# Eight cores, four graph layers: epsilon on diagonal copies, adjacency tiles split for rounded products in layers 1 and 2

## Chip, cores and metric

One Trainium2 chip, 8 cores. Each core computes one of the eight graphs of the batch with the same program and without talk between cores. The time is the device time of the slowest core, in microseconds (us); the number given for a kernel is the median of its runs.

## What is computed

Per graph there are N = 1024 nodes of D = 128 features and a dense 1024x1024 adjacency matrix in f32. Four layers follow each other, each on a normed copy of x and added back to x (the reference, cut to what matters):

```python
h = maximum(layernorm(x), 0); x = x + L0(h, adj, ...)   # and so for L1, L2, L3
# L0: agg = epsilon * x + adj @ x ; h = agg @ W1 + b1 (H = 512)
#     out = silu(rmsnorm(h) * rms_weight) @ W2 + b2
# L1: h = layer_norm(x) * gamma + beta ; agg = adj @ h
#     out = x + relu(agg @ W_rel + b_rel + h @ W_root)
# L2: out = adj @ (x @ weight) + bias
# L3: A = (adj != 0); five steps:
#     m = h @ weight[l]; agg = A^T @ m; h = gru_cell(agg, h, w_ih, w_hh, b_ih, b_hh)
#     out = h * mask
```

## The kernel before

**Tiles.** The 1024 nodes are KT = 8 tiles of 128; the result of a gather (adj @ x) is held in two PSUM banks of 128x512, GATHER[0] and GATHER[1], one for each half c of the nodes. `adj_raw[:, c, m, :]` is the 128x512 tile of the transposed adjacency for half c and source tile m; "cols c m" on SyncE's queue loads it (256 KB). "rows t" loads 128 full rows of adj (512 KB) into `rows`, four buffers, from which `edge` on VectorE makes the fp8 tile `edges[:, t, :]` of ones and zeros that the GRU steps use. Norms go in four parts p of two tiles each.

**Engines and order.** There is no loop at run time. Each engine runs a list written out by hand (SP_ORDER, PE_ORDER, ACT_ORDER, DVE_ORDER, POOL_ORDER); a step "gather 0 1 2" calls the function `gather(0, 1, 2)`, which issues its waits on semaphores and its instructions. An engine runs its list strictly in order, so a step that waits holds all that stand behind it.

**Products.** A layer's gather, `gather(layer, c, q)` at L446, multiplies the two tiles of part q, each an f32 128x512 product with `adj_raw` (L457). Other products are split: an operand is rounded to fp32r ("hi", by ScalarE's Copy), the rest is the difference ("lo", by VectorE or GpSimd), and three rounded passes hi*hi, lo*hi, hi*lo make one product (`product`, L403 to L411). A turn (L415) transposes 128x128 tiles against the identity.

**Layer 0.** `eps_h` (L438) adds epsilon times x as products of the x tiles with epsilon's identity (`eps_ident`, made on VectorE at L859 after a broadcast load of epsilon). `spread` (L424) makes the 128 equal rows of b1, rms_weight and of gamma, beta and the bias of layer 2 out of one line each, with f32 products over a matrix of ones; ScalarE copies them out (L813, L817, L821). Then per tile t: b1 and mlp1 (three banks in turn), `square` on ScalarE, `msq` and `rms` on GpSimd, `rms` on VectorE (L954, writes `hid`), `silu` on ScalarE, hidT (turn and split), and per pair of tiles mlp2 (L502 to L506), its bias (ScalarE L737), its turn and x1 (VectorE L968).

**Layer 1.** Two norms behind each other (stats 1, stats 2), `centre` (L921) and `affine` (L929) on VectorE make `inner`, the input of the gather; `power` on GpSimd (L1100) makes 1/sqrt of variances. Then root, conv (product), conv relu on ScalarE (L750), convT. "fold" multiplies the GRU weights of a step together (L563). **Layer 2.** scale 3 (L912), relu3 on ScalarE (L699) write `cb`, the gather's input; conv 2 multiplies by the layer's weight. **GRU steps.** agg s a c (L583) gathers with fp8 edges; rh, zh, hn, r, z, in are gate products; hT turns the new state.

## Time and profile before

| what | us |
|---|---|
| median of the runs (lowest, highest) | 175.82 (175.71, 176.03) |
| the profiled execution, device time | 176.71 |
| its span on core 6, the slowest | 174.9 |
| spans of the eight cores | 173.1 to 174.9 |
| TensorE busy in the span | 164.3 |
| VectorE, ScalarE, GpSimd busy | 104.0, 76.8, 61.0 |

The span runs from the first to the last instruction of a core; the device time has a little more at both ends. PE is TensorE, PEld its weight loads, DVE VectorE, ACT ScalarE, POOL GpSimd, SP SyncE; SPq is the queue of SyncE that issues loads. Busy times are unions over the records of an engine, and records of PE overlap, so a record of PE is longer than the pace at which they follow each other.

### The profile page before, as it was taken

The page shows a single profiled execution, that of the slowest core. Times are in us where ns is not written, and L with a number is a line of the kernel's source. Part 1 is how long each engine was busy: PE and PEld are TensorE (multiplying, and loading weights), DVE is VectorE, ACT ScalarE, POOL GpSimd, SP SyncE. Part 2 cuts the span into 40 slices and gives each one's busy share as a digit, 9 for nine tenths or more (in the row PEclk, how much of TensorE's full clock was granted, in tenths as well). Part 3 has the DMA queues.
Part 4 walks back from the last instruction along what each step waited for, and adds up shares of the span by engine and source line. Part 5 has one row for each costly group of instructions (what it writes and reads, how often), then busy time and mean ns, then how long its engine had stood idle before and what let it go on. Part 6 is the DMA issues. An engine that isn't in the chain of part 4 may idle for free.

```text
span 174.9 us, 2294 instructions; the slowest of 8 cores (173.1 to 174.9 us)
## 1 busy us (share of the span) xinstructions
PE 164.3 (94%) x732; PEld 105.7 (60%) x732; DVE 104.0 (59%) x279; ACT 76.8 (44%) x145; POOL 61.0 (35%) x87
## 2 busy tenths in 40 slices
PE   6999699998899999999999999999999999999941
PEld 6945274887744555446665765685578548665830
DVE  3702215689899678958771683376247635733694
ACT  2234337798536222310513851465156316531850
POOL 1404016234339012742344274036406612560220
PEclk9999999999999999999999999999999999999997
DMA  5779999700000340000000000000000000000003
GB/s 150 200 217 279 315 350 329 268 31 2 4 0 0 120 120 0 4 0 0 4 0 0 0 0 4 0 0 0 0 0 0 4 0 0 4 4 0 0 3 117
DMA packets 5056, 11.04 MB, mean 63 GB/s; under 512 B 818, under 2 KB 1203, under 8 KB 5044
## 3 DMA queue, kind: packets, MB, share of 16 engines
q1 hardware_dynamic: 4896, 10.89, 19.8%
q8 instruction: 6, 0.10, 0.2%
q10 hardware_dynamic: 148, 0.01, 0.1%
q14 instruction: 6, 0.05, 0.1%
HBM read 10.37 MB, written 0.52 MB: 62 GB/s over the span
## 4 chain that ended last, share of the span: by engine, by line
PE 72%; DVE 7%; SPq 6%; DMA 5%; ACT 3%; POOL 2%; issue 2%; DVEq 0%; ACTq 0%
PE bank L583 20%; PE bank L457 19%; PE bank L411 6%; PE bank L415 5%; DMA adj_raw<-in_adjT 5%; PE bank L407 5%; PE bank L408 5%; SPq L374 4%; DVE gru_work L1030 2%; POOL h_lo L1151 1%; DVE gru_work L1023 1%; PE bank L563 1%; DVE gru_work L1015 1%; SPq L395 1%; ACT gru_work L801 1%
## 5 line engine op out<-in xcount | busy, mean ns | idle before, releaser
L457 PE MATMUL bank<-adj_raw,cb 128*128 128x512 f32 x64 | 28.7, 596 | 1.5 <-DMA adj_raw<-in_adjT 1.3
L1100 POOL TENSOR_TENSOR rstd<-vareps,neghalf 128x2 f32<-128x2 f32 x20 | 14.5, 732 | 36.1 <-DVE vareps L896 18.8
L1134 POOL TENSOR_TENSOR gru_work<-gru_work,h 128x512 f32<-128x512 f32 x10 | 12.9, 1286 | 33.7 <-ACT gru_work L789 33.7
L457 PEld LDWEIGHTS bank<-adj_raw,cb 128*128 128x128 f32 x64 | 11.8, 190 | 15.3 <-issue 11.7
L583 PE MATMUL bank<-edges,gn_hi 128*128 128x512 fp8e4 x80 | 20.6, 380 | 0.2
L583 PE MATMUL bank<-edges,gn_lo 128*128 128x512 fp8e4 x80 | 20.5, 379 | 0.0
L1005 DVE SCALAR_TENSOR_TENSOR s_lo<-bank,s_hi 128x512 fp32r<-128x512 f32 x10 | 6.9, 692 | 18.6 <-ACT s_hi L769 18.6
L457 PE MATMUL bank<-adj_raw,h 128*128 128x512 f32 x32 | 14.7, 592 | 0.0
L769 ACT ACTIVATE s_hi<-bank 128x512 fp32r<-128x512 f32 x10 | 6.0, 598 | 17.6 <-PE bank L583 17.6
L407 PE MATMUL bank<-h_hi,w_hi 128*128 128x512 f32 x32 | 13.7, 427 | 0.0
L583 PEld LDWEIGHTS bank<-edges,gn_lo 128*128 128x128 f16 x80 | 7.8, 98 | 9.4
L411 PE MATMUL bank<-h_lo,w_hi 128*128 128x512 f32 x32 | 12.8, 399 | 0.4 <-POOL h_lo L1151 0.4
L1151 POOL TENSOR_TENSOR h_lo<-h,h_hi 128x512 fp32r<-128x512 f32 x10 | 12.8, 1280 | 0.8
L407 PE MATMUL bank<-s_hi,w_hi 128*128 128x512 f32 x30 | 12.8, 428 | 0.0
L583 PEld LDWEIGHTS bank<-edges,gn_hi 128*128 128x128 f16 x80 | 7.3, 98 | 9.2 <-issue 1.6
L1148 POOL TENSOR_SCALAR h_hi<-h 128x512 fp32r<-128x512 f32 x10 | 6.2, 621 | 18.3 <-DVE h L1038 12.3
L408 PE MATMUL bank<-h_hi,w_lo 128*128 128x512 f32 x32 | 12.5, 391 | 0.0
L703 ACT ACTIVATE ag_hi<-bank 128x512 fp32r<-128x512 f32 x6 | 3.6, 597 | 19.4 <-PE bank L457 19.4
L411 PE MATMUL bank<-s_lo,w_hi 128*128 128x512 f32 x30 | 11.8, 392 | 0.0
L408 PE MATMUL bank<-s_hi,w_lo 128*128 128x512 f32 x30 | 11.7, 390 | 0.0
L1030 DVE TENSOR_TENSOR gru_work<-gru_work 128x512 f32<-128x512 f32 (+1 forms) x11 | 8.0, 731 | 6.1 <-ACT gru_work L801 6.0
L941 DVE TENSOR_TENSOR ag_lo<-bank,ag_hi 128x512 fp32r<-128x512 f32 x6 | 4.2, 692 | 10.2 <-ACT ag_hi L703 10.0
(131 smaller groups left out, 329.4 us busy)
## 6 DMA issues: line engine op xcount, KB each, us to landing
adj_raw<-in_adjT SPq DMA_DIRECT2D x16, 256.0 KB, 9.4
rows<-in_adj SPq DMA_DIRECT2D x8, 512.0 KB, 10.6
gru_work<-in_weights SPq DMA_DIRECT2D x1, 704.0 KB, 14.3
xb<-in_x SPq DMA_DIRECT2D x2, 256.0 KB, 4.5
gru_work<-in_weights SPq DMA_DIRECT2D x2, 256.0 KB, 9.5
out<-xb SPq DMA_DIRECT2D x1, 256.0 KB, 2.0
out<-xb SPq DMA_DIRECT2D x2, 128.0 KB, 1.9
gru_work<-in_weights SPq DMA_DIRECT2D x1, 192.0 KB, 10.7
```

Source lines behind the costliest of these rows:

```text
L374: sp.dma_start(adj_raw[:, c, m, :], adjT[m * P:(m + 1) * P, half(c)]).then_inc(adj_in[c * KT + m], 16)
L407: pe.matmul(ps, wh, mh, start=start, stop=False)
L408: pe.matmul(ps, wl, mh, start=False, stop=False)
L411: return pe.matmul(ps, wh, ml, start=False, stop=stop)
L415: last = pe.transpose(ps[:, j * P:(j + 1) * P], source, ident[:, :])
L457: last = pe.matmul(GATHER[c][:, :], (cb, inner, cb)[layer][:, m, :], adj_raw[:, c, m, :], start=(m == 0), stop=(m == KT - 1))
L583: last = pe.matmul(P_S[c][:, :], piece[:, m, :], edges[:, m, half(c)], start=(a == 0 and m == 0 and piece is gn_hi), stop=(a == 1 and m == ...
L1005: dve.scalar_tensor_tensor(s_lo[:, half(c)], P_S[c][:, :], 1.0 / STATE_SCALE, s_hi[:, half(c)].bitcast(F32), ALU.mult, ALU.subtract).then_ ...
L1030: dve.tensor_tensor(rows_of, rows_of, r_t[:, c, within(q)], ALU.mult).then_inc(new_part_done, 1)
L1100: pool.tensor_tensor(rstd[j][:, ts], vareps[j][:, ts], neghalf[:, ts], ALU.pow).then_inc(rstd_done[j], 1)
L1134: pool.tensor_tensor(z_t[:, c, :], z_t[:, c, :], h[:, half(c)], ALU.mult).then_inc(old_part_done, 1)
L1151: pool.tensor_tensor(h_lo[:, half(c)], h[:, half(c)], h_hi[:, half(c)].bitcast(F32), ALU.subtract).then_inc(h_lo_done, 1)
```

## The change

It does these things:
- Epsilon is loaded as one of 20 columns that now stand in the same rows as x (`x_and_cols`). The eight 128x128 tiles on the diagonal of adjT are copied with epsilon added to their diagonal (`diagonal`, VectorE, "eps m"); in layer 0 a half's diagonal tiles are multiplied beside the diagonal from `adj_raw` (`around_diagonal`) and on it from the copies (`gather_diagonal`, "diag c"). Layer 0 stays in f32.
- All 16 tiles of `adj_raw` are split into `adjT_hi` (ScalarE, "adj c m") and `adjT_lo` (VectorE for half 0, GpSimd for half 1), and so are the inputs of layers 1 and 2 ("input layer p": hi on ScalarE, lo on GpSimd). The gathers of layers 1 and 2 are three rounded passes.
- `hid` now lies in `adj_raw`'s half 0, and `rows` in half 1: rms t waits for adj_lo of half 0, rows 0 to 3 wait for the second gather of layer 0 and for adj_lo of half 1.
- The spreads are gone: b1 is loaded into two rows of a zeroed tile (ACT's queue), `share` holds ones, and rms_weight and the affine lines come as broadcast loads on SyncE's queue ("broadcast 0", "broadcast 1").
- The orders of all engines are written anew, those of the GRU steps too.

The diff, cut to its core:

```diff
 SP_ORDER = [
-    "x 0, cols 0 0, x 1, cols 0 1, cols 0 2, cols 0 3, cols 0 4, cols 0 5, weights 0, cols 0 6",
-    "cols 0 7, cols 1 0, weights 1, columns, cols 1 1, cols 1 2, cols 1 3, cols 1 4, rows 0, cols 1 5",
-    "cols 1 6, cols 1 7, weights 2, rows 1, rows 2, rows 3, weights 3, rows 4, rows 5, rows 6, rows 7",
-    "store 0, store 1 0, store 1 1",
+    "x 0, x 1, cols 0 0, cols 0 1, cols 0 2, cols 0 3, cols 0 4, cols 0 5, weights 0, cols 0 6",
+    "cols 0 7, cols 1 0, cols 1 1, cols 1 2, cols 1 3, broadcast 0, cols 1 4, cols 1 5, cols 1 6",
+    "cols 1 7, weights 1, weights 2, broadcast 1, weights 3, rows 0, rows 1, rows 2, rows 3, rows 4",
+    "rows 5, rows 6, rows 7, store 0, store 1 0, store 1 1",
...
 PE_ORDER = [
-    "warm 14, more 8, spread 0, spread 1, spread 2, gather 0 0 0, gather 0 0 1, eps 0 0, eps 0 1",
-    "gather 0 0 2, gather 0 0 3, gather 0 1 0, eps 1 0, b1 0, b1 1, eps 1 1, b1 2, mlp1 0, mlp1 1",
-    "mlp1 2, gather 0 1 1, gather 0 1 2, gather 0 1 3, b1 3, hidT 0, hidT 1, mlp1 3, b1 4, mlp1 4",
-    "b1 5, mlp1 5, mlp2 0, hidT 2, hidT 3, mlpT 0, b1 6, mlp1 6, b1 7, hidT 4, mlp1 7, hidT 5, mlp2 1",
-    "mlpT 1, mlp2 2, hidT 6, hidT 7, mlpT 2, mlp2 3, gather 1 0 0, mlpT 3, gather 1 1 0, fold 0",
-    "gather 1 0 1, yT 0, gather 1 1 1, gather 1 0 2, gather 1 0 3, yT 1, root 0, conv 1 0",
-    "gather 1 1 2, convT 0, gather 1 1 3, fold 1, root 1, conv 1 1, fold 2, convT 1, gather 2 1 0",
-    "gather 2 0 0, gather 2 0 1, gather 2 0 2, gather 2 0 3, gather 2 1 1, conv 2 0, gather 2 1 2",
-    "gather 2 1 3, fold 3, fold 4, h0T 0, conv 2 1, agg 0 0 0, agg 0 0 1, zh 0 0, rh 0 0, hn 0 0",
-    "h0T 1, agg 0 1 0, agg 0 1 1, r 0 0, z 0 0, in 0 0, rh 0 1, r 0 1, zh 0 1, hn 0 1, z 0 1, in 0 1",
-    "hT 0 0, rh 1 0, hn 1 0, agg 1 0 1, hT 0 1, agg 1 0 0, agg 1 1 0, agg 1 1 1, r 1 0, zh 1 0, z 1 0",
...
+    "warm 24, b1 0, b1 1, b1 2, gather 0 0 0, gather 0 0 1, gather 0 0 2, diag 0, gather 0 0 3",
+    "gather 0 1 0, mlp1 0, gather 0 1 1, mlp1 1, mlp1 2, b1 3, mlp1 3, gather 0 1 2, diag 1",
+    "gather 0 1 3, b1 4, b1 5, hidT 0, hidT 1, mlp1 4, mlp1 5, mlp2 0, hidT 2, hidT 3, mlpT 0, b1 6",
+    "b1 7, mlp1 6, mlp1 7, hidT 4, hidT 5, mlp2 1, mlp2 2, mlpT 1, hidT 6, mlpT 2, hidT 7, mlp2 3",
+    "mlpT 3, gather 1 1 0, fold 0, gather 1 0 0, yT 0, fold 1, gather 1 0 1, gather 1 1 1",
+    "gather 1 0 2, gather 1 0 3, yT 1, root 0, conv 1 0, gather 1 1 2, convT 0, gather 1 1 3, root 1",
+    "fold 2, conv 1 1, convT 1, fold 3, gather 2 1 0, gather 2 0 0, gather 2 0 1, gather 2 0 2",
+    "gather 2 0 3, gather 2 1 1, conv 2 0, gather 2 1 2, gather 2 1 3, fold 4, conv 2 1, h0T 0",
+    "agg 0 0 0, agg 0 0 1, rh 0 0, zh 0 0, hn 0 0, h0T 1, agg 0 1 0, agg 0 1 1, r 0 0, z 0 0, in 0 0",
+    "rh 0 1, r 0 1, zh 0 1, z 0 1, hn 0 1, hT 0 0, in 0 1, agg 1 0 0, hn 1 0, agg 1 0 1, hT 0 1",
+    "zh 1 0, rh 1 0, agg 1 1 0, agg 1 1 1, r 1 0, z 1 0, in 1 0, rh 1 1, in 1 1, hn 1 1, r 1 1",
...
 ACT_ORDER = [
-    "lines, table 0, epsilon, norm 0 0, bias, norm 0 1, norm 0 2, weights 0, norm 0 3, gather 0 0",
-    "rmsrows, affine, square 0, square 1, square 2, weights 1, silu 0, silu 1, weights 2, silu 2",
-    "gather 0 1, hidT 0, hidT 1, square 3, square 4, square 5, silu 3, mlp2 0, hidT 2, hidT 3, silu 4",
-    "square 6, silu 5, hidT 4, square 7, hidT 5, norm 1 0, mlp2 1, silu 6, silu 7, mlp2 2, hidT 6",
-    "hidT 7, norm 1 1, mlp2 3, norm 1 2, norm 1 3, weights 3, fold 0, yT 0, table 1, gather 1 0, yT 1",
-    "relu 0, gather 1 1, relu 1, relu3 0, relu3 1, relu3 2, fold 1, fold 2, relu3 3, gather 2 0",
...
+    "b1, table 0, bias, norm 0 0, norm 0 1, adj 0 0, norm 0 2, adj 0 1, norm 0 3, adj 0 2, adj 0 3",
+    "adj 0 4, weights 0, adj 0 5, gather 0 0, adj 0 6, adj 0 7, adj 1 0, square 0, adj 1 1, adj 1 2",
+    "square 1, square 2, square 3, silu 0, weights 1, silu 1, weights 2, silu 2, gather 0 1, hidT 0",
+    "hidT 1, square 4, square 5, silu 3, mlp2 0, hidT 2, hidT 3, silu 4, silu 5, square 6, hidT 4",
+    "hidT 5, square 7, norm 1 0, mlp2 1, mlp2 2, silu 6, silu 7, hidT 6, hidT 7, adj 1 3, norm 1 1",
+    "adj 1 4, weights 3, mlp2 3, input 1 0, norm 1 2, adj 1 5, adj 1 6, input 1 1, norm 1 3, adj 1 7",
+    "yT 0, fold 0, input 1 2, input 1 3, table 1, fold 1, gather 1 0, yT 1, relu 0, gather 1 1",
+    "relu 1, relu3 0, input 2 0, relu3 1, input 2 1, fold 2, fold 3, relu3 2, input 2 2, relu3 3",
...
 DVE_ORDER = [
...
-    "var 1 1, veps 2 0, veps 1 1, hidT 6, hidT 7, affine 0, x1 2, stats 2 1, stats 1 2, var 2 1",
-    "var 1 2, veps 1 2, veps 2 1, centre 1, x1 3, affine 1, stats 1 3, stats 2 2, var 1 3, var 2 2",
-    "veps 1 3, veps 2 2, centre 2, stats 2 3, var 2 3, affine 2, veps 2 3, biases, centre 3, affine 3",
-    "edge 2, skip 0, skip 1, yT 0, gather 1 0, edge 3, yT 1, skip 2, skip 3, conv 1 0, stats 3 0",
-    "var 3 0, fold 0, veps 3 0, gather 1 1, conv 1 1, scale 3 0, stats 3 1, var 3 1, veps 3 1",
-    "conv 1 2, conv 1 3, scale 3 1, stats 3 2, var 3 2, veps 3 2, stats 3 3, var 3 3, veps 3 3",
-    "scale 3 2, scale 3 3, edge 4, edge 5, fold 1, fold 2, gather 2 0, edge 6, edge 7, conv 2 0",
...
-    "h 4 1 0, zn 4 1 1, h 4 1 1, hT 4 1 0, hT 4 1 1",
+    "setup, share, stats 0 0, var 0 0, stats 0 1, veps 0 0, var 0 1, bias, veps 0 1, stats 0 2",
+    "var 0 2, veps 0 2, stats 0 3, var 0 3, veps 0 3, eps 0, eps 1, eps 2, eps 3, adj 0, adj 1, adj 2",
+    "weights, gather 0 0, adj 3, adj 4, adj 5, adj 6, rms 0, eps 4, eps 5, eps 6, eps 7, adj 7, rms 1",
+    "rms 2, rms 3, gather 0 1, hidT 0, hidT 1, rms 4, rms 5, hidT 2, x1 0, hidT 3, stats 1 0, var 1 0",
+    "veps 1 0, hidT 4, hidT 5, rms 6, stats 2 0, rms 7, x1 1, var 2 0, stats 1 1, centre 0, veps 2 0",
+    "var 1 1, hidT 6, veps 1 1, hidT 7, affine 0, x1 2, stats 2 1, stats 1 2, var 2 1, var 1 2, x1 3",
+    "veps 1 2, veps 2 1, centre 1, stats 1 3, affine 1, stats 2 2, var 1 3, var 2 2, veps 1 3",
+    "veps 2 2, centre 2, stats 2 3, var 2 3, veps 2 3, affine 2, centre 3, affine 3, edge 0, edge 1",
+    "skip 0, fold 0, yT 0, gather 1 0, skip 1, skip 2, skip 3, yT 1, conv 1 0, conv 1 1, stats 3 0",
+    "stats 3 1, var 3 0, gather 1 1, veps 3 0, var 3 1, veps 3 1, biases, scale 3 0, scale 3 1",
+    "conv 1 2, conv 1 3, stats 3 2, var 3 2, veps 3 2, stats 3 3, var 3 3, veps 3 3, scale 3 2",
+    "scale 3 3, edge 2, edge 3, edge 4, fold 1, fold 2, edge 5, fold 3, gather 2 0, edge 6, conv 2 0",
+    "stats 4 0, conv 2 1, stats 4 1, var 4 0, var 4 1, veps 4 0, veps 4 1, edge 7, gather 2 1",
...
+    "zn 4 1 0, zn 4 1 1, h 4 1 0, h 4 1 1, hT 4 1 0, hT 4 1 1",
...
 POOL_ORDER = [
-    "ident, power 0 0, power 0 1, power 0 2, power 0 3, msq 0, rms 0, msq 1, rms 1, msq 2, rms 2",
-    "weights 1, msq 3, rms 3, msq 4, rms 4, msq 5, rms 5, msq 6, rms 6, msq 7, rms 7, power 1 0",
-    "power 2 0, weights 2, power 2 1, power 2 2, power 1 1, power 1 2, power 2 3, weights 3",
...
+    "ident, power 0 0, power 0 1, power 0 2, power 0 3, msq 0, rms 0, adj 0, msq 1, rms 1, msq 2",
+    "msq 3, rms 2, rms 3, adj 1, weights 1, weights 2, msq 4, rms 4, msq 5, rms 5, msq 6, rms 6",
+    "msq 7, rms 7, adj 2, power 1 0, power 2 0, adj 3, adj 4, input 1 0, power 2 1, input 1 1",
+    "power 2 2, power 1 1, power 1 2, power 2 3, input 1 2, input 1 3, adj 5, adj 6, power 1 3, adj 7",
+    "weights 3, power 3 0, power 3 1, input 2 0, input 2 1, power 3 2, power 3 3, input 2 2",
+    "input 2 3, bl2 0, bl2 1, bl2 2, bl2 3, power 4 0, power 4 1, split 0 0, power 4 2, power 4 3",
...
+        x_and_cols = sb("x_and_cols", [P, C + KT * D], F32)
+        cols = x_and_cols[:, 0:C]
+        xb = x_and_cols[:, C:].rearrange("p (t d) -> p t d", d=D)
...
+        hid = adj_raw[:, 0, :, :]
+        rows = adj_raw[:, 1, :, :].rearrange("p (t a) n -> p t (a n)", a=2)
...
+                else:
+                    sp.wait_ge(ag_done[0][1], 1)
+                    sp.wait_ge(adj_lo_done[1], 2 * t + 2)
...
+            def gather_diagonal(c):
+
+                pe.wait_ge(diagonal_done, (c + 1) * TC)
+                pe.wait_ge(normed[0], (c + 1) * TC)
+                for j in range(TC):
+                    m = c * TC + j
+                    pe.matmul(GATHER[c][:, j * P:(j + 1) * P], cb[:, m, :], diagonal[:, m, :],
+                              start=False, stop=False)
+
+            def around_diagonal(c, m):
+
+                j = m % TC
+                pieces = [slice(0, j * P), slice((j + 1) * P, CH)]
+                for piece in pieces:
+                    if piece.start < piece.stop:
+                        last = pe.matmul(GATHER[c][:, piece], cb[:, m, :], adj_raw[:, c, m, piece],
+                                         start=(m == 0), stop=(m == KT - 1))
+                return last
 
             def gather(layer, c, q):
-                if layer == 2:
-                    pe.wait_ge(relu_done, q + 1)
-                else:
-                    pe.wait_ge(normed[(0, 2)[layer]], q + 1)
                 if layer and q == 0:
                     pe.wait_ge(ag_lo_done[layer - 1][c], 1)
-                for m in part_tiles(q):
-                    if layer == 0:
+                if layer:
+                    pe.wait_ge(fn_hi_done[layer], q + 1)
+                    if layer == 1:
+                        pe.wait_ge(adj_hi_done[c], 2 * q + 2)
+                    for m in part_tiles(q):
+                        pe.matmul(GATHER[c][:, :], fn_hi[layer][:, m, :], adjT_hi[:, c, m, :],
+                                  start=(m == 0), stop=False)
+                    pe.wait_ge(fn_lo_done[layer], q + 1)
+                    for m in part_tiles(q):
+                        pe.matmul(GATHER[c][:, :], fn_lo[layer][:, m, :], adjT_hi[:, c, m, :],
+                                  start=False, stop=False)
+                    if layer == 1:
+                        pe.wait_ge(adj_lo_done[c], 2 * q + 2)
+                    for m in part_tiles(q):
+                        last = pe.matmul(GATHER[c][:, :], fn_hi[layer][:, m, :], adjT_lo[:, c, m, :],
+                                         start=False, stop=(m == KT - 1))
+                else:
+                    for m in part_tiles(q):
+                        pe.wait_ge(normed[0], m + 1)
                         pe.wait_ge(adj_in[c * KT + m], 16)
-                    last = pe.matmul(GATHER[c][:, :], (cb, inner, cb)[layer][:, m, :], adj_raw[:, c, m, :],
-                                     start=(m == 0), stop=(m == KT - 1))
+                        if m // TC == c:
+                            last = around_diagonal(c, m)
+                        else:
+                            last = pe.matmul(GATHER[c][:, :], cb[:, m, :], adj_raw[:, c, m, :],
+                                             start=(m == 0), stop=(m == KT - 1))
...
+            def adj_hi(c, m):
+                act.wait_ge(adj_in[c * KT + m], 16)
+                act.activation(adjT_hi[:, c, m, :], adj_raw[:, c, m, :], ACT.Copy
+                               ).then_inc(adj_hi_done[c], 1)
+
...
+            def input_hi(layer, p):
+                if layer == 1:
+                    act.wait_ge(normed[2], p + 1)
+                else:
+                    act.wait_ge(relu_done, p + 1)
+                    act.wait_ge(mlp_done, PARTS)
+                src = (None, inner, cb)[layer]
+                act.activation(fn_hi[layer][:, part(p), :], src[:, part(p), :], ACT.Copy
+                               ).then_inc(fn_hi_done[layer], 1)
...
+            def add_epsilon(m):
+                c, j = divmod(m, TC)
+                dve.wait_ge(adj_in[c * KT + m], 16)
+                if m == 0:
+                    dve.wait_ge(ident_done, 2)
+                    dve.wait_ge(x_in[0], 16)
+                dve.scalar_tensor_tensor(diagonal[:, m, :], ident[:, :], col(EPSC),
+                                         adj_raw[:, c, m, j * P:(j + 1) * P], ALU.mult, ALU.add
+                                         ).then_inc(diagonal_done, 1)
...
+            def adj_lo(m):
+                dve.wait_ge(adj_hi_done[0], m + 1)
+                dve.tensor_tensor(adjT_lo[:, 0, m, :], adj_raw[:, 0, m, :],
+                                  adjT_hi[:, 0, m, :].bitcast(F32), ALU.subtract
+                                  ).then_inc(adj_lo_done[0], 1)
...
+                dve.wait_ge(adj_lo_done[0], t + 1)
...
+            def input_lo(layer, p):
+                pool.wait_ge(fn_hi_done[layer], p + 1)
+                pool.tensor_tensor(fn_lo[layer][:, part(p), :], (None, inner, cb)[layer][:, part(p), :],
+                                   fn_hi[layer][:, part(p), :].bitcast(F32), ALU.subtract
+                                   ).then_inc(fn_lo_done[layer], 1)
...
+            def adj_lo(m):
+                pool.wait_ge(adj_hi_done[1], m + 1)
+                pool.tensor_tensor(adjT_lo[:, 1, m, :], adj_raw[:, 1, m, :],
+                                   adjT_hi[:, 1, m, :].bitcast(F32), ALU.subtract
+                                   ).then_inc(adj_lo_done[1], 1)
```

## Rows read from the trace of the kernel before

**Rows 1.** The page, part 1: busy us (share of the span) and instructions.
```profile
PE 164.3 (94%) x732; PEld 105.7 (60%) x732; DVE 104.0 (59%) x279; ACT 76.8 (44%) x145; POOL 61.0 (35%) x87
```

**Rows 2.** Stages: stretch, length, busy (records) of PE, PEld, DVE, ACT, POOL; clock, DMA, GB/s.
```profile
0.00:21.30 21.30, 18.33 (x77) 12.17 (x77) 7.26 (x34) 7.37 (x15) 4.23 (x14) 1.00 0.80 230
...
34.70:47.40 12.70, 11.48 (x88) 10.35 (x87) 11.51 (x36) 10.20 (x24) 5.28 (x11) 1.00 0.04 15
47.40:68.40 21.00, 20.87 (x71) 11.19 (x70) 17.26 (x72) 8.11 (x16) 6.56 (x9) 1.00 0.17 50
68.40:86.50 18.10, 18.10 (x66) 9.75 (x65) 14.23 (x44) 4.92 (x11) 7.97 (x14) 1.00 0.01 2
86.50:168.00 81.50, 80.90 (x380) 52.74 (x378) 43.60 (x74) 36.36 (x58) 31.43 (x31) 1.00 0.00 1
```

**Rows 3.** The same view for two other stretches.
```profile
38.70:58.70 20.00, 18.82 (x91) 12.37 (x91) 18.30 (x77) 11.34 (x27) 9.37 (x14) 1.00 0.04 7
10.00:31.20 21.20, 19.75 (x64) 10.55 (x63) 6.29 (x13) 9.28 (x22) 5.34 (x11) 1.00 0.97 309
```

**Rows 4.** The chain in order of time: start us, us, what.
```profile
47.55 1.72 PE bank L457 x4
...
60.06 0.23 PE bank L411
```

**Rows 5.** Issue of cols 1 1; landings of cols 0 7, 1 1, 1 7, rows 7; core 0.
```profile
11.83 0.67 SPq L374 DMA_DIRECT2D adj_raw<-in_adjT  x1
...
L374 SPq DMA_DIRECT2D adj_raw<-in_adjT x1: 717/717/717, 9.0 to 9.0; - x1
DMA to landing us min/median/max: 7.5/7.5/7.5
...
DMA to landing us min/median/max: 9.4/9.4/9.4
...
L374 SPq DMA_DIRECT2D adj_raw<-in_adjT x1: 569/569/569, 17.5 to 17.5; - x1
DMA to landing us min/median/max: 10.5/10.5/10.5
...
DMA to landing us min/median/max: 3.5/3.5/3.5
...
core 0: 173.1 us, clock 0.987
```

**Rows 6.** Timeline: start us, us, what: first gather, its rounding on ACT, mlp2 0.
```profile
10.77 3.61 PE L457 MATMUL bank<-adj_raw,cb 128*128 128x512 f32 x8
...
19.15 0.60 ACT L703 ACTIVATE ag_hi<-bank 128x512 fp32r<-128x512 f32 x1 [2.50 <-PE bank L457]
...
34.68 0.28 PE L502 MATMUL bank<-h_hi,w_hi 128*128 128x256 f32 x1
```

**Rows 7.** Timeline: durations of a rounding, an input's ACT pass, differences, rms, a power.
```profile
15.27 0.61 ACT L826 ACTIVATE w_hi<-gru_work 128x512 fp32r<-128x512 f32 x1
...
67.59 0.41 ACT L699 ACTIVATE cb<-cb 128x256 f32<-128x256 f32 x1
...
20.39 0.68 DVE L1061 TENSOR_TENSOR w_lo<-gru_work,w_hi 128x512 fp32r<-128x512 f32 x1
...
34.66 0.75 DVE L954 SCALAR_TENSOR_TENSOR hid<-bank,rrms,rms_b 128x512 f32<-128x512 f32 x1 [0.84 <-POOL rrms L1114]
...
28.20 1.28 POOL L1120 TENSOR_TENSOR w_lo<-gru_work,w_hi 128x512 fp32r<-128x512 f32 x1
...
41.49 0.70 POOL L1100 TENSOR_TENSOR rstd<-vareps,neghalf 128x2 f32<-128x2 f32 x1
```

**Rows 8.** Timeline, 53 to 58 us: affine 2 and 3 on DVE, weights 3 on POOL.
```profile
53.12 0.58 DVE L929 SCALAR_TENSOR_TENSOR h<-h,rstd,affine_b 128x128 f32<-128x128 f32 x2
...
54.68 1.34 DVE L929 SCALAR_TENSOR_TENSOR h<-h,rstd,affine_b 128x128 f32<-128x128 f32 x2
...
54.61 0.99 POOL L1120 TENSOR_TENSOR w_lo<-gru_work,w_hi 128x384 fp32r<-128x384 f32 x1
```

153 lines of the change are left out of this document (62 added, 91 removed), and 49 rows, old and new, of tables (ACT_ORDER, DVE_ORDER, PE_ORDER, POOL_ORDER).

## The prediction, made before the changed kernel ran

> **What bounds the kernel now.** I read four views of core 6, the slowest. The page's busy times come first: TensorE (PE) is busy 94% of the span [rows 1]. So what counts is PE's work plus PE's few holes. The stretches say where the holes are [rows 2]: 18.33 of the first 21.30 us are busy, 11.48 of 12.70 in the MLP, 20.87 of 21.00 in layer 1, all 18.10 of layer 2, and 80.90 of 81.50 in the five GRU steps. The other engines average well under that, but VectorE (DVE) has 18.30 of 20.00 us busy around the inputs of layer 1 [rows 3]; that is the place where a cover can run out. The chain in order of time gives the pace of PE, which the overlapped durations of single records hide: four records (two f32 products of 128x512) take 1.72 us, so one f32 product is 0.86 us; a rounded pass of the same size is 0.23 us [rows 4]. I price an f32 product of 128 columns at a quarter, 0.22 us. Last, the start: the only long hole before 31 us ends with a column tile, cols 1 1, issued at 11.83 and landing 9.4 us later [rows 5]. It is queued behind weights 1 and the 128 rows of columns [rows 5]. Core 0 needs 1.8 us less than core 6 for the same program [rows 5]; the time goes by a core on which the loads are late.
>
> The span is 174.9 us in an execution that the device timed at 176.71; the median of the runs is 175.82. I make the sum against the span and take the difference off the median.
>
> **The change, part by part.** Times are those of core 6, end to end of each stage.
>
> *Stage A, to the start of the first mlp2 (34.68 before [rows 6]).* Out: three f32 spreads over ones (PE has them ahead of its first gather at 10.77 [rows 6]), the eight products with epsilon's matrix (8 x 0.22 = 1.8 us; half of them beside the loads), ACT's two row copies. In: epsilon sits on the diagonal copies. Where a tile m lies on its half's diagonal, the 512 columns become 384 beside it and 128 with the copy. At f32's price by columns this part costs nothing beyond what it replaces. Warm products go from 22 to 24, ahead of the loads. Eight additions of epsilon on DVE (a quarter of a plane, at most 0.3 as an estimate from 0.68) and eight differences at 0.68 [rows 7] make 7.8 us, on an engine with 6.29 us busy of 21.2 [rows 3]; ACT gets eleven roundings of 0.61 [rows 7] = 6.7 us beside 9.28 busy of 21.2 [rows 3]. Both fit if their order follows the landings. b1 now comes as two small loads, and both ACT (bias ahead of norm 0 0) and DVE (bias ahead of veps 0 1) stand behind it. The spread of before waited for such small loads too; without its 2.4 us and with ACT's and DVE's steps of b1 in the way, the first gather can start near 10.0, and then runs at the pace of the columns. The last tile of the first half, cols 0 7, landed at 9.0 + 7.5 = 16.5 [rows 5]. PE ends the first half at 18.0 (before: 19.15 [rows 6]).
> Then the queue: weights 1, columns and rows 0 leave it ahead of cols 1 7, and one 256 KB broadcast enters. That is 0.5 MB less; at the 309 GB/s of [rows 3] it is 1.6 us: cols 1 7 at 26.4 instead of 17.5 + 10.5 = 28.0 [rows 5]. The late wait is now double: the second diagonal needs eps 7 on DVE, which needs cols 1 7; behind it in DVE's order stand adj 7, rms 1, 2, 3 and the low part of the gather. With cols 1 7 at 26.4: eps 26.8, adj 27.5, three rms at 0.75 [rows 7] end at 29.8; PE finishes the gather at 29.0 (mlp1 3 already in it), ACT rounds it by 30.0, DVE's low part comes at 30.7, mlp1 4 and 5 end at 31.8, where mlp2 0 starts. **-2.9 us.** From below: DVE's chain alone with a landing 1 us later gives -1.9; from above, with cols 1 7 at 24.5, PE's own work gives -4.4.
>
> *Stage B, to the end of mlp2 3 (47.55).* Same work, another order (b1 6 and b1 7 stand together, mlp2 2 goes ahead of hidT 6). Before it has 1.22 us of holes [rows 2]. Walking the hid chain square, msq, rms, silu, turn through the new orders, I end at 44.0, **-0.6**; bounds 0 and -1.2. Two roundings for layer 1 are put between hidT 7 and the bias of mlp2 3; that is paid in C.
>
> *Stage C, layer 1 to its second turn (68.4).* Sixteen f32 products of 0.86 become 48 passes of 0.228: 16 x (0.86 - 0.684) = -2.8 us. New stalls: mlpT 3 now comes directly behind mlp2 3, and its bias on ACT waits behind adj 1 3, norm 1 1, adj 1 4 and weights 3: PE idle 44.0 to 45.3, +1.3; before, the first gather lay there, from 47.55 on [rows 4]. The first gather's input needs one more ACT pass (0.41 [rows 7]) and a POOL difference (above the 0.70 of a power it can hardly be, nor above 0.99 for 128x384 [rows 8]; I take 0.7, in line with 0.99 and the 1.28 of 128x512 [rows 7]): +0.5. POOL gets six differences of 1.28 and four of 0.7 beside eight powers of 0.7 [rows 7] and weights 3 (1.0 [rows 8]): 7.7 + 2.8 + 5.6 + 1.0 = 17.1 us between 38.7 and 59, 85% busy where it was 9.37 of 20.00 [rows 3]. My walk has adj 7 of POOL ready at 57.7 and PE wanting it at 60.6, so it is hidden with 2.9 us to spare. A late conv relu adds +0.4. Sum -2.8 + 2.2 = **-0.6**.
>
> Now the cover. The row shows that DVE and POOL are not free of each other: affine 3 took 1.34 us for its two instructions while POOL made a difference of 0.99; affine 2 took 0.58 beside powers only [rows 8]. So 1.34 - 0.58 = +0.76 for one meeting. In stage C ten planes on POOL meet centre, affine and skip on a DVE that is 92% busy. The lower bound is 0 (all meetings in slack), the upper ten times 0.76 = 7.6 us; only those of the first input, and a part of the later ones, reach PE, since its gathers have 1 to 2 us of slack. I take **+1.0**, nearest to one full meeting and some rest.
> The Trainium skill, SBUF — State Buffer, section Who interferes with whom, says that a DVE instruction with two SBUF inputs contends with a GpSimd instruction that reads SBUF, and that the later fully blocks. The 1.34 us agree with that; by that rule alone, with each of the ten meetings on PE's path, the time would come out as in the slower rival below.
>
> *Stage D, layer 2 to the first GRU gather (86.5).* Again -2.8 us. Stalls: the low part of tiles 4 and 5 through relu, ACT and POOL about +0.5; conv 2 1 now has only fold 4 between it and the last gather, so the rounding of the sum (0.6 and 0.7) shows as +0.7 less what fold 4 hides; scale 4 has moved behind the gather's low part, +0.2. Gates of rows: rows 0 to 3 now wait for POOL's adj 1, 3, 5, 7 on SP's queue; behind them stand rows 4 to 7 and the stores. A lone row tile lands in 3.5 us [rows 5], so edge 7 is ready near 78, before the 81 at which the GRU needs four of them. Sum -2.8 + 1.1 = **-1.7**, bounds -0.5 and -2.8.
>
> *Stage E, GRU and tail.* No work changes; the order does. PE had 0.60 us of holes in 81.5 [rows 2], so it can gain at most 0.6 in the steps; one turn or gather put too early in each of four steps would cost 0.2 to 0.4 each. I take 0, bounds -0.6 and +1.0. The tail's four half instructions of DVE change places: 0, bounds -0.3 and +0.4.
>
> Sum: -2.9 - 0.6 - 0.6 + 1.0 - 1.7 = **-4.8 us**: span 170.1, median 175.8 - 4.8 = **171.0**.
>
> **The rivals.** *Covers fail (POOL and DVE bound layer 1).* POOL is 85% and DVE 92% busy; two more full meetings and a late relu chain in layer 2 take 2.0 us more: 173.0. For it: [rows 3, 8]. Against: PE's slack. Chance 0.20. *Columns come early.* Without epsilon's 128 tiny rows the first column tiles land sooner, PE is packed from 10 us, and the new orders close the GRU's holes: stage A -4.2, C without a meeting -0.4, E -0.4: 168.8. For it: PE's 3.0 us of holes before 21.3 [rows 2], and core 0's span [rows 5]. Chance 0.15. *The clock falls while PE waits for columns between 10 and 16 us.* Then f32 products at 1.2 GHz would take 1.72 for some time; four of them cost 3.4: 174.4. Against: the granted clock stood at 1.00 (2.4 GHz) through the first 21.3 us with 3.0 idle [rows 2]. Chance 0.04. *Slower:* POOL as the bound of gather 1 1 3. Its low products want all eight differences; if every POOL plane blocks or waits for a DVE instruction of 0.7, and so do the powers queued behind, 18 instructions x 0.7 = 12.6 us put adj 7 at 70.3 instead of 57.7. It passes PE's slack of 2.9 us, and is slower than before from 7.7 us of delay on; at 12.6 the result is 180.7. Chance 0.03. *The passes are not as cheap, or the change does nothing:* they are the same shapes as the gates' 0.23; 0.01 for no difference.
>
> **How the numbers follow.** Forecast 0.57 (169.5 to 172.2), covers fail 0.20, early 0.15, clock 0.04, slower 0.03, no difference 0.01. The range 168.6 to 173.4 takes in the forecast and most of its two neighbours. A difference of 0.2% is about what a measurement of this kernel tells from none; all cases but the last two are faster by more: 0.96, 0.01 same, 0.03 slower.
>
> **What would show it.** Right: mlp2 0 starts near 32, the layer 1 turn ends near 65, the first GRU gather starts near 81.5, and from there 88 us to the end. Gathers of layers 1 and 2 as 96 rounded records at 0.23 us of pace. Wrong: PE waiting for POOL's adjT_lo or fn_lo by more than 2 us; waiting for diagonal or ag_hi after 29 us; a granted clock under 1.00 before 20 us; GRU over 89 us.

## The result and the profile after

| | before | after |
|---|---|---|
| median of the runs, us (lowest, highest; runs) | 175.93 (175.71, 176.49; 4) | 178.18 (177.81, 178.46; 4) |
| ratio, 95% interval | | 1.0122 (1.0089 to 1.0154) |
| span of the slowest core, of a middle core | 174.9, 173.6 | 176.0, 175.4 |
| TensorE, VectorE, ScalarE, GpSimd busy | 164.3, 104.0, 76.8, 61.0 | 159.3, 115.3, 87.5, 80.4 |

The change makes the kernel 2.25 us slower; 171.0 was forecast. In some executions cores of one die show a lower granted clock and take longer; those are in no ratio of this document. TensorE's busy time is 5.0 us shorter, as the page's first part says (it answers to [rows 1]), and its idle time in the span has grown by more than that, from 10.6 to 16.7 us:

```profile
PE 159.3 (91%) x770; PEld 110.3 (63%) x770; DVE 115.3 (65%) x292; ACT 87.5 (50%) x167; POOL 80.4 (46%) x103
```

The stretches of core 7, the slowest, in the columns of [rows 2], cut at the times where the stages of the kernel before began and ended. There PE was busy for 11.48, 20.87, 18.10 and 80.90 us of the last four. Now:

```profile
0.00:21.30 21.30, 19.27 (x92) 14.18 (x93) 11.88 (x43) 12.93 (x26) 5.14 (x17) 1.00 0.89 221
21.30:34.70 13.40, 12.32 (x71) 9.70 (x70) 8.36 (x15) 9.52 (x23) 8.84 (x14) 1.00 0.58 186
34.70:47.40 12.70, 9.42 (x67) 7.88 (x65) 11.81 (x39) 9.76 (x24) 7.31 (x10) 1.00 0.08 19
47.40:68.40 21.00, 18.89 (x83) 13.64 (x82) 20.31 (x70) 10.79 (x23) 13.09 (x16) 1.00 0.36 113
68.40:86.50 18.10, 16.09 (x79) 12.26 (x79) 13.53 (x44) 5.41 (x12) 12.05 (x16) 1.00 0.19 62
86.50:168.00 81.50, 81.10 (x376) 51.39 (x375) 44.28 (x74) 37.01 (x58) 32.68 (x31) 1.00 0.00 1
```

PE idles 3.28 us of the third stretch, 2.11 of the fourth, 2.01 of the fifth. VectorE is busy for 20.31 of 21.00 us, where it was 17.26; GpSimd has doubled, 6.56 to 13.09. PE's timeline names the longer holes, in brackets at the end of a row (length, then who ended it; "issue" where the profile shows nobody):

```profile
31.57 0.28 PE L527 MATMUL bank<-h_hi,w_hi 128*128 128x256 f32 x1
...
40.94 0.66 PE L430 MATMUL bank<-ident,adj_raw 128*128 128x128 f32 x4 [0.86 <-ACT adj_raw L756]
...
43.02 0.36 PE L527 MATMUL bank<-s_hi,w_hi 128*128 128x256 f32 x1 [0.78 <-ACT s_hi L762]
...
45.33 0.44 PE L430 MATMUL bank<-ident,cb 128*128 128x128 f32 x2 [0.65 <-ACT cb L776]
46.75 0.70 PE L465 MATMUL bank<-adjT_hi,fn_hi 128*128 128x512 f32 x2 [0.99 <-issue]
...
53.05 0.62 PE L465 MATMUL bank<-adjT_hi,fn_hi 128*128 128x512 f32 x2
53.50 0.62 PE L469 MATMUL bank<-adjT_hi,fn_lo 128*128 128x512 f32 x2
53.95 0.62 PE L474 MATMUL bank<-adjT_lo,fn_hi 128*128 128x512 f32 x2
...
66.00 0.50 PE L426 MATMUL bank<-ag_lo,w_hi 128*128 128x512 f32 x1 [0.49 <-DVE ag_lo L983]
67.28 0.66 PE L430 MATMUL bank<-ident,adj_raw 128*128 128x128 f32 x4 [0.78 <-ACT adj_raw L789]
...
68.47 0.71 PE L465 MATMUL bank<-adjT_hi,s_hi 128*128 128x512 f32 x2
69.20 0.73 PE L469 MATMUL bank<-adjT_hi,s_lo 128*128 128x512 f32 x2
69.77 0.63 PE L474 MATMUL bank<-adjT_lo,s_hi 128*128 128x512 f32 x2
70.23 0.63 PE L465 MATMUL bank<-adjT_hi,s_hi 128*128 128x512 f32 x2
...
74.71 0.73 PE L469 MATMUL bank<-adjT_hi,s_lo 128*128 128x512 f32 x2 [1.04 <-POOL s_lo L1152]
...
84.71 0.30 PE L568 MATMUL bank<-w_hi,ag_hi 128*128 128x128 f32 x1 [0.86 <-DVE ag_lo L983]
```

In an unbroken row of passes two follow the two before them by 0.45 us (53.05, 53.50, 53.95), so a pass takes the 0.23 us at which it was priced from [rows 4]. But where a part begins, the first pairs take longer, with no hole shown and no row that says why: 0.73 and 0.57 us from 68.47 to 69.77, then 0.46. Their records overlap, so what counts is the time from the start of each record to the start of the next one, holes left out. The 16 f32 products of a layer took 13.74 us in the kernel before, on every core. The 48 passes take 12.3 us in layer 1 (cores 4 to 7) and 12.1 in layer 2. So the split saves 3.1 us in both layers together, and not 32 x (0.86 - 0.684) = 5.6.

The first mlp2 starts at 31.57 (31.8 forecast). Then come holes that the kernel before did not have.

The 0.99 in front of layer 1 is labelled issue. What it waits for is the first input: VectorE's affine 0 ends at 46.20, ScalarE's high part of it runs from 46.24 to 46.66, and PE starts at 46.75. Why affine 0 ends so late stands in the rows of VectorE (first) and GpSimd:

```profile
43.60 2.60 DVE L965 SCALAR_TENSOR_TENSOR h<-h,rstd,affine_b 128x128 f32<-128x128 f32 x2
...
56.04 2.12 DVE L1036 SCALAR_TENSOR_TENSOR x_and_cols<-ca,rstd,x_and_cols 128x128 f32<-128x128 f32 x2
...
72.18 1.89 DVE L972 TENSOR_SCALAR edges<-adj_raw 128x1024 fp8e4<-128x1024 f32 x3
```
```profile
43.48 2.57 POOL L1158 TENSOR_TENSOR adjT_lo<-adj_raw,adjT_hi 128x512 fp32r<-128x512 f32 x2 [1.05 <-ACT adjT_hi L723]
...
56.67 2.64 POOL L1158 TENSOR_TENSOR adjT_lo<-adj_raw,adjT_hi 128x512 fp32r<-128x512 f32 x2
...
72.32 3.03 POOL L1152 TENSOR_TENSOR s_lo<-cb,s_hi 128x256 fp32r<-128x256 f32 x2 [0.69 <-ACT s_hi L733]
```

affine 0 takes 2.60 us, where affine 2 took 0.58 [rows 8]: almost the time of the two adjacency differences beside it, 2.57. It makes the input of layer 1, and x1 2 and all the statistics are queued behind it. The skips (second row of each) meet two more differences. The third pair is the other way round: the conversions of edges on VectorE hold up GpSimd's low part of layer 2's input, 3.03 us for two, and PE waits 1.04 us for it.

A profile of one core hides what belongs to that core, so here are the stage lengths in us, each the median over the eight cores of the profiled execution, read off PE's timelines. A ends at the first mlp2, B at the first gather of layer 1, C at the first of layer 2, D at the first GRU gather, E at the end of the span. (As each column has its own median, a row does not quite add up to its span.) The later kernels stand in it too:

| kernel | A | B | C | D | E | span |
|---|---|---|---|---|---|---|
| before | 33.13 | 12.71 | 20.85 | 18.14 | 88.69 | 173.6 |
| after | 30.81 | 15.18 | 21.79 | 18.05 | 89.40 | 175.4 |
| e1_memset | 30.48 | 14.12 | 19.74 | 18.05 | 89.44 | 171.7 |
| e11_long | 31.14 | 14.11 | 19.86 | 18.05 | 89.27 | 172.7 |
| e5_place2 | 31.04 | 14.03 | 21.24 | 17.12 | 89.27 | 172.9 |
| e6_place5 | 31.65 | 14.04 | 19.87 | 17.12 | 89.51 | 172.1 |
| e8_order | 30.81 | 14.50 | 24.21 | 18.05 | 89.21 | 176.7 |
| e9_both | 31.26 | 14.36 | 21.83 | 16.78 | 89.20 | 173.5 |
| e12_best | 31.25 | 14.36 | 19.86 | 16.78 | 89.30 | 171.7 |
| e7_f32 | 31.12 | 13.97 | 21.93 | 18.59 | 89.34 | 175.1 |
| e13_f32old | 30.45 | 12.72 | 20.85 | 18.14 | 88.71 | 170.9 |
| e14_splitold | 30.93 | 14.45 | 20.60 | 17.78 | 88.71 | 172.5 |

### The profile page after: what moved, and what is told of

It reads as the page before. It is cut to its first block, busy times and chain, and to the rows that moved or that the text cites. A ratio compares the mean times of both kernels' runs of the same rounds, so it can differ in the third digit from the quotient of the medians.

```text
span 176.0 us, 2449 instructions; the slowest of 8 cores (174.3 to 176.0 us)
## 1 busy us (share of the span) xinstructions
PE 159.3 (91%) x770; PEld 110.3 (63%) x770; DVE 115.3 (65%) x292; ACT 87.5 (50%) x167; POOL 80.4 (46%) x103
## 4 chain that ended last, share of the span: by engine, by line
PE 56%; DVE 15%; SPq 8%; DMA 7%; issue 5%; ACT 4%; POOL 3%; POOLq 1%; DVEq 0%
PE bank L608 20%; PE bank L426 7%; PE bank L422 7%; PE bank L423 7%; DMA gru_work<-in_weights 7%; SPq L384 6%; PE bank L430 5%; DVE x_and_cols L1036 3%; DVE h L965 2%; DVE stats L911 2%; PE bank L469 1%; PE bank L474 1%; POOL s_lo L1152 1%; POOL rstd L1143 1%; DVE ag_lo L983 1%
## 5 line engine op out<-in xcount | busy, mean ns | idle before, releaser
L811 ACT ACTIVATE s_hi<-bank 128x512 fp32r<-128x512 f32 x10 | 6.0, 599 | 18.1 <-PE bank L608 18.1
L1203 POOL TENSOR_SCALAR h_hi<-h 128x512 fp32r<-128x512 f32 x10 | 6.7, 671 | 17.4 <-DVE h L1081 9.6
L1206 POOL TENSOR_TENSOR h_lo<-h,h_hi 128x512 fp32r<-128x512 f32 x10 | 13.1, 1311 | 0.8
L849 ACT ACTIVATE gn_hi<-bank 128x512 f16<-128x512 f32 x8 | 4.8, 597 | 14.6 <-PE bank L430 14.6
L1158 POOL TENSOR_TENSOR adjT_lo<-adj_raw,adjT_hi 128x512 fp32r<-128x512 f32 x8 | 10.9, 1370 | 1.1 <-ACT adjT_hi L723 1.1
L742 ACT ACTIVATE ag_hi<-bank 128x512 fp32r<-128x512 f32 x6 | 3.6, 594 | 15.2 <-PE bank L474 12.7
L430 PE MATMUL bank<-ident,h 128*128 128x128 f32 x48 | 7.8, 287 | 2.6 <-DVE h L1081 2.6
L1088 DVE SCALAR_TENSOR_TENSOR gn_lo<-bank,gn_hi 128x512 f16<-128x512 f32 x8 | 5.5, 690 | 6.9 <-ACT gn_hi L849 6.9
## 6 DMA issues: line engine op xcount, KB each, us to landing
rms_b<-in_lines SPq DMA_DIRECT2D x1, 256.0 KB, 10.6
```

What stands on the lines that cost most here:

```text
L430: last = pe.transpose(ps[:, j * P:(j + 1) * P], source, ident[:, :])
L1158: pool.tensor_tensor(adjT_lo[:, 1, m, :], adj_raw[:, 1, m, :], adjT_hi[:, 1, m, :].bitcast(F32), ALU.subtract).then_inc(adj_lo_done[1], 1)
L1206: pool.tensor_tensor(h_lo[:, half(c)], h[:, half(c)], h_hi[:, half(c)].bitcast(F32), ALU.subtract).then_inc(h_lo_done, 1)
```

## The experiments

Each was timed beside the kernel before on the same chip; ratios are to that, with their 95% intervals. The changed kernel's 1.0122 is the other mark; one per cent is 1.76 us. Orders not shown are as in the changed kernel. A collision is called here what the rows above show: an instruction of VectorE and one of GpSimd that lengthen each other. First, do the collisions cost?

**e1_memset.** GpSimd's `adj_lo`:
```diff
             def adj_lo(m):
                 pool.wait_ge(adj_hi_done[1], m + 1)
+                if m >= 2:
+                    pool.memset(adjT_lo[:, 1, m, :].bitcast(F32), 0.0).then_inc(adj_lo_done[1], 1)
+                    return
```


> The changed kernel with six of GpSimd's eight differences for half 1 (tiles 2 to 7) replaced by a memset that reads no SBUF; it leaves out the low part of those tiles. Theory A (GpSimd's reads and VectorE's instructions with two SBUF inputs shut each other out, and VectorE is nearly full there): affine 0 falls from 2.60 us for its two instructions to about 0.6, the eight skips from 753 ns each to about 340, layer 1 gets shorter by 3 to 4 us and the time falls from 178.2 to 174.5 to 175.5. Rival B (the three rounded passes and the new waits on ScalarE are what costs, not GpSimd): the rows get shorter, the time stays within 0.5 of 178.2. Rival C (GpSimd is too full as such): PE's waits for fn_lo go away too, by 0.4 only.

174.84 us, ratio 0.9938 (0.9917 to 0.9958): 3.2 us under the changed kernel, theory A. The numbers it returns lack the low part of six tiles; it stands here for its time alone. But a memset is also shorter than a difference (0.53 us for 1.3), so the queue of GpSimd may have been the cost. The control:

**e11_long.**
```diff
                 if m >= 2:
+                    pool.memset(scratch[:, m - 2, :], 0.0)
                     pool.memset(adjT_lo[:, 1, m, :].bitcast(F32), 0.0).then_inc(adj_lo_done[1], 1)
```


> A control on the run with memsets: there GpSimd's six late subtractions of 1.3 us were replaced by memsets of 0.53 us, which took away the reading of SBUF and also 0.8 us of queue time each. Here each memset is followed by a second one, of 768 more elements, into a tile that nobody reads, so that GpSimd's queue is about as long as in the changed kernel (two memsets, 1.0 to 1.3 us) and still reads nothing. As there, the low part of half 1's tiles 2 to 7 is left out. Theory A (mutual blocking is the cost): within 0.6 us of the run with single memsets, 174.8 to 175.5, with affine 0 at 0.3 us an instruction. Rival B (the length of GpSimd's queue, which holds up rstd and fn_lo): back at the changed kernel, 177.5 to 178.3.

176.07 us, 0.9985 (0.9956 to 1.0014): by the ratios 0.8 us over e1, a little more than the 0.6 of theory A, and 2.4 under the changed kernel. GpSimd then VectorE on core 1:

```profile
43.04 0.74 POOL L1160 MEMSET scratch<- 128x768 bf16 x1 [1.04 <-ACT adjT_hi L724]
43.71 0.53 POOL L1161 MEMSET adjT_lo<- 128x512 f32 x1
44.18 0.74 POOL L1160 MEMSET scratch<- 128x768 bf16 x1
44.86 0.52 POOL L1161 MEMSET adjT_lo<- 128x512 f32 x1
...
43.18 0.61 DVE L966 SCALAR_TENSOR_TENSOR h<-h,rstd,affine_b 128x128 f32<-128x128 f32 x2
```

GpSimd works as long as before beside affine 0, and affine 0 takes 0.61 us. Stages B and C are 1.1 and 1.9 us shorter than in the changed kernel; against e1 they lose 0.1. So the blocking costs 3 us there and the queue 0.1. The total keeps 2.4 of the 3.2 us; the rest stands mostly in stage A, 31.1 for 30.5 us, where both run the same instructions. That the loads spread so much from run to run is likely, but no run shows it.

**e2_edges.** VectorE: `scale 3 3, fold 1, fold 2, edge 2, edge 3, edge 4, edge 5, fold 3`, where edges 2 to 4 stood ahead of fold 1.

> The changed kernel with edge 2, 3, 4 on VectorE moved from before to behind fold 1 and fold 2. Theory A (edges in VectorE's fast form hold GpSimd out too): input 2 2 and 2 3 on GpSimd fall from 3.03 us together to about 1.5, TensorE's wait of 1.04 us in layer 2 goes, time 178.2 to about 177.2. Rival B (the wait is only GpSimd's own queue): 3.03 stays, time unchanged.

178.0, 1.0108 (1.0083 to 1.0132). A miss, and core 1 says why, VectorE then GpSimd:

```profile
72.43 2.49 DVE L972 TENSOR_SCALAR edges<-adj_raw 128x1024 fp8e4<-128x1024 f32 x4
...
71.63 0.74 POOL L1152 TENSOR_TENSOR s_lo<-cb,s_hi 128x256 fp32r<-128x256 f32 x1 [0.69 <-ACT s_hi L733]
72.56 2.94 POOL L1152 TENSOR_TENSOR s_lo<-cb,s_hi 128x256 fp32r<-128x256 f32 x1 [0.19 <-ACT s_hi L733]
```

The third of GpSimd's differences runs free in 0.74 us; the edges, 1 us later than in the changed kernel, now meet the fourth, which stretches to 2.94, and PE waits 1.15 us for it. The collision was moved and not removed.

**e3_weights.** ScalarE: `silu 0, silu 1, silu 2, gather 0 1, weights 1, weights 2, hidT 0`.

> The changed kernel with weights 1 and weights 2 on ScalarE moved behind gather 0 1. ScalarE stood 2.46 us before weights 1 waiting for its load, and the rounding of the gather came at 29.18 where TensorE had ended it near 27.9. Both theories: mlp2 0 starts 1.0 to 1.3 us earlier. Theory A: what follows keeps most of it unless GpSimd's adj 3 and 4 meet affine 0 longer; time 177.0 to 177.6. Rival B: 176.9.

178.38, 1.0135 (1.0098 to 1.0173): no gain, and both theories miss. The first mlp2 starts 0.2 us earlier (A is 30.57), not 1.0 to 1.3, and B is 0.3 us longer. ScalarE's rounding of the sum is no longer late, but mlp2 then waits for the weights' low part from GpSimd (core 1):

```profile
29.58 0.19 PEld L527 LDWEIGHTS bank<-h_hi,w_hi 128*128 128x128 f32 x1 [0.37 <-POOL w_lo L1175]
```

**e5_place2, e6_place5.** If only the meeting counts, the same work elsewhere is free. In e5, ScalarE has `silu 0, adj 1 3, adj 1 4, weights 1`, GpSimd `weights 2, adj 2, msq 4, rms 4, msq 5, rms 5, adj 3, adj 4`, VectorE `fold 3, edge 2, edge 3, edge 4, edge 5`. e6 adds adj 1 5 behind weights 1, adj 1 6 behind mlp2 1 and adj 1 7 behind hidT 7 on ScalarE, adj 5 and 6 behind rms 6 and rms 7 on GpSimd, and VectorE makes the low part of tile 7 itself behind skip 0.

> The changed kernel with the same work in another order: ScalarE makes the high parts of tiles 3 and 4 of half 1 behind silu 0 (it idles 1.24 us there for a weight DMA), GpSimd subtracts tiles 2, 3 and 4 before 36 us, where VectorE reads PSUM, and edges 2 to 5 on VectorE go behind fold 3. Theory A (the two engines block each other only where VectorE has two SBUF inputs or the fp8 conversion, so the place decides): affine 0 takes 0.6 us and not 2.6, layer 1 starts 1.5 to 2 us earlier, TensorE's wait of 1.0 us for s_lo goes: 3.0 us less than the changed kernel, 175.2 (174.5 to 176.0). Rival B (the start of layer 1 hangs on ScalarE's queue, and the two copies that go ahead delay silu and the MLP): within 0.7 us of the changed kernel, 177.5 to 178.5.

> As the other placement run, and further: high parts of tiles 5, 6 and 7 of half 1 early as well, GpSimd subtracts 5 and 6 between the RMS powers before 40 us, and VectorE subtracts tile 7 itself behind skip 0. Nothing of GpSimd's meets the skips. Theory A: the skips take 0.34 us each and not 0.55 to 1.05 (eight of them, 2.7 us of VectorE less), ag_lo of layer 1 comes in time and TensorE's waits of 0.5 us for it and for fn_lo go: 1.0 us less than the other placement run, 174.2 (173.4 to 175.0), faster than before by 0.9%. Rival B (VectorE's lateness there is hidden): equal to the other placement run within 0.3 us. Rival C (the copies that ScalarE takes ahead of silu and mlp2 delay the MLP): 1 us over the other placement run.

e5: 176.42, 1.0013 (0.9985 to 1.0042), 1.9 us under the changed kernel; 3.0 were expected. e6: 174.97, 0.9927 (0.9901 to 0.9952), 3.4 us under the changed kernel and 1.3 under before, with every instruction of the change still there. VectorE and GpSimd of e6, core 1:

```profile
43.62 0.61 DVE L965 SCALAR_TENSOR_TENSOR h<-h,rstd,affine_b 128x128 f32<-128x128 f32 x2
...
69.33 0.74 POOL L1159 TENSOR_TENSOR s_lo<-cb,s_hi 128x256 fp32r<-128x256 f32 x1 [0.69 <-ACT s_hi L733]
70.27 0.74 POOL L1159 TENSOR_TENSOR s_lo<-cb,s_hi 128x256 fp32r<-128x256 f32 x1 [0.19 <-ACT s_hi L733]
```

B, C and D are 1.1, 1.9 and 0.9 us shorter; e5 has the same but for 1.4 of C (the skips). Stage A is 0.8 longer in e6. One meeting is left there or made new: on core 0 of e5 VectorE's last copy of epsilon got its column tile late and then took 1.47 us for 0.35, beside GpSimd's difference of 1.26 us:

```profile
25.94 1.47 DVE L894 SCALAR_TENSOR_TENSOR diagonal<-ident,x_and_cols,adj_raw 128x128 f32<-128x128 f32 x1 [0.82 <-DMA adj_raw<-in_adjT]
```

PE stood for 2.35 us behind it, and the stretch from 27 to 30 us shows a granted clock of 0.53; that core took 175.6 us, the other seven 172.1 to 174.1.

Theory A stands in the stages: without the collisions B to D are 4.0 us shorter, and the time 3.4. Yet stage B of e6 is still 1.3 us longer than before, E 0.8. The next runs ask why.

**e7_f32.** Everything of the split is taken out, the start, the epsilon copy and all orders stay:
```diff
-                    pe.wait_ge(fn_hi_done[layer], q + 1)
...
+                    pe.wait_ge(normed[2] if layer == 1 else relu_done, q + 1)
                     for m in part_tiles(q):
-                        pe.matmul(GATHER[c][:, :], fn_hi[layer][:, m, :], adjT_hi[:, c, m, :],
...
+                        last = pe.matmul(GATHER[c][:, :], (None, inner, cb)[layer][:, m, :], adj_raw[:, c, m, :],
+                                         start=(m == 0), stop=(m == KT - 1))
```


> The changed kernel's start, column copy of epsilon and GRU orders, with the gathers of layers 1 and 2 in fp32 as before: no high and low parts of adjacency tiles or inputs on any engine, hid and rows in tiles of their own. TensorE then spends 32 x (0.86 - 0.685) = 5.6 us more than the changed kernel. Theory A (the helper work and its collisions eat more than the passes save, the new start alone is a gain): first mlp2 at 30.6, then 142.5 to 141.3 us as before on a median core (33.1 to 173.6 is 140.5, plus 0.8 for the GRU): span 172, time 174.3 (173.5 to 175.0), faster than before by 1%. Rival B (the start's gain is not carried on by the MLP stage, whatever the gathers): 176.5 to 177.2, over before. Rival C (the split pays for its helper work): 178.5 or more.

177.34, 1.0067 (1.0047 to 1.0087): rival B of that run. The start is 2.0 us earlier, and the stages behind it, with the same work as before, give back 3.4. Against it the changed kernel, with the split, is 1.0 us slower (1.0122 to 1.0067), and e6, with the split and without most collisions, 2.5 us faster (0.9927).

**e13_f32old.** e7 with the orders of before from the first mlp2 on, on four engines; edges 0 to 3 stand a place or more later.

> The fp32 variant (the changed kernel's start and column copy of epsilon, gathers of layers 1 and 2 in fp32, no helper work) with the orders of before on TensorE, ScalarE, VectorE and GpSimd from the first mlp2 to the end; edges 0 to 4 a place later than before, since rows come later. The fp32 variant started mlp2 2.0 us earlier on a median core and lost it again: MLP 14.0 us for 12.7, layer 1 21.9 for 20.9, layer 2 18.6 for 18.1, GRU 89.4 for 88.8. Theory A (the orders that the change wrote for the split gathers cost that, even without any helper work): all four stages go back to the lengths of before, span 171.7, time 174.1 (173.5 to 174.8), ratio 0.988. Rival B (the stages are longer because they start earlier and wait for loads of weights and rows, whatever the order): 176 to 177.5, as the fp32 variant.

173.82, 0.9869 (0.9815 to 0.9922): theory A, and the lowest ratio of the study. All eight cores have 12.7, 20.9, 18.1 and 88.5 to 88.8 us again. So the orders that the change wrote cost 3.5 us (1.0067 to 0.9869) without any split in them: 1.3 in B, 1.1 in C, 0.4 in D, 0.6 in E. Some of it shows in PE's timeline of e7: hidT 6, convT 1 and conv 2 1 stand directly behind what they need, with holes of 0.87, 0.78 and 0.86 us. In e13's (core 1) the holes from 30 to 95 us are two:

```profile
38.24 0.44 PE L424 MATMUL bank<-ident,cb 128*128 128x128 f32 x2 [0.57 <-ACT cb L744]
...
41.83 0.36 PE L510 MATMUL bank<-s_hi,w_hi 128*128 128x256 f32 x1 [0.61 <-ACT s_hi L730]
```

**e14_splitold.** The fourth corner: e6's split and placement, orders of before from the first mlp2 on, but mlpT 3 straight behind mlp2 3 and edges 2 to 5 and 7 late.

> The other corner of the square: the split gathers with the collisions out of the way (helper work where the further placement run has it), and the orders of before from the first mlp2 to the end on all four engines, but mlpT 3 straight behind mlp2 3, edges 2 to 5 behind the folds, edge 7 behind ag_lo of layer 2, h0T 0 ahead of conv 2 1 as before. Theory A (the passes are worth their 5.6 us where neither collisions nor the orders take them): MLP 13.4 us, layer 1 19.9, layer 2 16.8, GRU 88.8, span 169.7, time 172.7 (171.8 to 174.0), under the fp32 variant with the orders of before. Rival B (the split inputs need the orders that the change wrote; with the old ones the low parts come late): 174.5 to 177. Rival C (a wait near a stage's start drops the granted clock, as in the run with h0T 0 ahead): over 177.

175.22, 0.9951 (0.9935 to 0.9966): 1.4 us over e13 (0.8%), rival B. The gathers take 12.45 and 12.32 us for 13.74 each, so 2.7 us are saved, but C and D are only 0.3 and 0.4 us shorter than in e13, and B is 1.7 longer. PE waits for parts that only the split has (fn_lo, s_lo), and longer for parts that both kernels have (the low part for mlp2, that of yT), which come later; some of its holes on core 1:

```profile
43.72 0.74 PE L531 MATMUL bank<-s_lo,w_hi 128*128 128x256 f32 x4 [0.41 <-DVE s_lo L1012]
45.02 0.44 PE L430 MATMUL bank<-ident,cb 128*128 128x128 f32 x2 [0.57 <-ACT cb L776]
55.01 0.73 PE L469 MATMUL bank<-adjT_hi,fn_lo 128*128 128x512 f32 x2 [0.28 <-POOL fn_lo L1159]
...
57.90 0.50 PE L426 MATMUL bank<-h_lo,w_hi 128*128 128x512 f32 x1 [0.80 <-DVE h_lo L1023]
...
66.92 0.73 PE L469 MATMUL bank<-adjT_hi,s_lo 128*128 128x512 f32 x2 [0.26 <-POOL s_lo L1159]
```

The hole of 0.57 is mlpT 3, which e14 has in front of the first gather and e13 behind it; so a part of its B is the place of that step.

Five other runs changed single places or one stage of the orders.

**e4_oldgru.** The GRU orders of before on all engines behind the changed start of the GRU.

> The changed kernel with the orders of the kernel before from the first GRU gate on, on all four engines. From the first GRU gather to the end it took 89.5 us against 88.5. If the new orders cost this, time falls by 0.6 to 1.0 to about 177.4; if it is the state in which the steps start (late split of the state, other waits), it stays at 178.2.

Its four executions took 177.74, 178.57, 194.94 and 197.12 us, so there is no ratio. In the profiled one (178.57) E is 89.54, as in the changed kernel. One hole stands in the first step (core 1):

```profile
89.61 0.47 PE L422 MATMUL bank<-h_hi,w_hi 128*128 128x512 f32 x1 [0.69 <-issue]
```

The row does not say who ended it. With h0T 0 ahead of conv 2 1 as well, in e13 and e14, this hole is gone and E is 88.7. So E's 0.7 us belong to the orders at its start and in its steps together; which of them was not separated.

**e8_order, e9_both, e10_h0.** Three places of PE's order as before (mlpT 3 behind the first gather part, hidT 7 ahead of mlpT 2, fold 2 between conv 1 1 and convT 1), alone (e8), on e6 (e9), and with h0T 0, scale 4 and edge 7 ahead (e10).

> The changed kernel with three places of TensorE's order as they were before: mlpT 3 behind the first gather part of layer 1 and not straight behind mlp2 3, hidT 7 ahead of mlpT 2 with silu 6 and 7 ahead of mlp2 2 on ScalarE, fold 2 between conv 1 1 and convT 1. Nothing of the collisions is touched. In the changed kernel TensorE waits there 0.64, 0.86 and 0.78 us, and 0.78 for s_hi. Theory A (the blocked affine 0 holds the start of layer 1 whatever TensorE's order, so mlpT 3's wait is only moved; the two others are worth what they hold): 0.8 us less than the changed kernel, 177.4 (176.9 to 177.9). Rival B (the order's waits add up, and were the loss): 2.5 us less, 175.5 or below.

> The further placement run (tiles 3 to 6 of half 1 early, tile 7 on VectorE, edges behind fold 3) and the three places of TensorE's order together; edge 5 one place later, behind ag_lo of layer 2. With the collisions gone nothing covers the waits of 0.86, 0.56 and 0.78 us any more, so all three should pay: 1.5 to 2 us under the placement run, 173.2 (172.6 to 174.2), which is 1.5% under before. Rival B (they are hidden by VectorE's and ScalarE's chain of the MLP): 174.5 to 175.

> As the combined run, and h0T 0 ahead of conv 2 1 as before, with scale 4 0 and 4 1 ahead of ag_lo of layer 2 and edge 7 one step earlier, so that the turn of 0.46 us fills part of the 0.86 us in which TensorE waits for that ag_lo. Expected 0.4 us under the combined run (0.1 to 0.7). Rival: ag_lo comes later by what the two scalings take (up to 0.6 us beyond the powers of GpSimd), and the run is equal to or 0.4 us over the combined one.

e8: 180.33, 1.0253 (1.0192 to 1.0314). e9: 176.72, 1.0036 (1.0011 to 1.0061). e10: 181.77, 1.0297 (1.0246 to 1.0349). All miss both theories. mlpT 3 feeds x1 3, and VectorE, which has that ahead of the next inputs in its order, stands still: C is 21.8 us in e9, 19.9 in e6, with the clock at 2.4 GHz in both. In e8 VectorE has 1.10 us of work from 45 to 48; PE idles 1.8 of the 3.0 us from 42 to 45, and then its granted clock falls to 1.2 GHz (the column behind the busy times; core 1):

```profile
42.00:45.00 3.00, 1.21 (x11) 1.01 (x9) 3.00 (x5) 2.06 (x6) 2.56 (x2) 1.00 0.21 22
45.00:48.00 3.00, 2.67 (x8) 1.48 (x8) 1.10 (x9) 0.16 (x1) 0.74 (x1) 0.78 0.40 156
48.00:51.00 3.00, 2.39 (x6) 1.61 (x6) 2.95 (x18) 2.04 (x5) 0.96 (x2) 0.50 0.02 5
51.00:54.00 3.00, 3.00 (x12) 2.37 (x10) 2.76 (x13) 1.53 (x4) 2.83 (x5) 0.58 0.00 0
```

C is 2.4 us longer than in the changed kernel, where the move without a fall cost 2.0 (e9 against e6). But the fall does not explain the rest: all eight cores of e8 fell, and the two with the shortest fall (cores 0 and 6) have 24.5 us of C, the other six 23.8 to 24.5.

In e10 D is 20.4 us for the 16.8 of e9. Here it is edge 7, which was put ahead of the statistics while its rows were on their way, VectorE then PE, core 1:

```profile
79.63 0.69 DVE L972 TENSOR_SCALAR edges<-adj_raw 128x1024 fp8e4<-128x1024 f32 x1 [1.64 <-DMA adj_raw<-in_adj]
...
84.52 0.66 PE L430 MATMUL bank<-ident,ca 128*128 128x128 f32 x4 [3.24 <-DVE ca L948]
```

**e12_best.** e6 with the latter two of the three places and edge 5 behind ag_lo of layer 2.

> The further placement run, and only those order changes that do not move x1 3: hidT 7 ahead of mlpT 2 with silu 6 and 7 ahead of mlp2 2, fold 2 between conv 1 1 and convT 1, edge 5 one place later; mlpT 3 stays straight behind mlp2 3, since the combined run showed VectorE waiting for it (layer 1 took 21.8 us with it moved and 19.9 without). Expected: the MLP stage 0.4 us and the turn 0.5 us shorter, edge 5 0.3 us: 1.0 us under the further placement run, 174.0 (173.3 to 174.8), 1.3% under before. Rival B (these waits are covered by VectorE's chain to affine 0): equal to the placement run, 175.0. Rival C (the fuller or emptier stretch around 45 us drops TensorE's granted clock, as in the two order runs): over 176.

174.86, 0.9921 (0.9892 to 0.9950): e6 again, rival B. D is 0.3 us shorter, B 0.3 longer. It differs from e9 in the place of mlpT 3 alone, so that place is worth the 2.0 us between them (1.0036 to 0.9921).

## Why the prediction was wrong

By its own steps, against core 6 of before as the forecast had it, with core 7 of after. *Start*: -2.9 forecast, 34.68 to 31.57 = -3.1. The size is right, the way to it only in part. The last column tile was there by 25.3 us, when the last copy of epsilon began, and not at 26.4. But then ScalarE, not VectorE's chain, held the sum back: it waited 2.46 us for the load of weights 1, which stands ahead of the rounding of the sum in its order, and rounded at 29.18:

```profile
27.19 0.63 ACT L860 ACTIVATE w_hi<-gru_work 128x512 fp32r<-128x512 f32 x1 [2.46 <-DMA gru_work<-in_weights]
```

That the two about cancel is luck. And core 6 was a core with late loads (the median core has 33.1), so part of that gain was not to be had: -2.3 on the median core, -2.7 in e13.

*MLP, to the end of mlp2 3*: -0.6 forecast. It ends at 44.05 + 0.63 = 44.7, 13.1 us behind the first mlp2, +0.2. The walk through the new order missed 0.86 and 0.78 us in which PE stands at a turn put directly behind its silu and at the hid's high part; with the old order e13 has 0.57 and 0.61.

*Layer 1*: -0.6, and +1.0 for the cover, so +0.4; measured from 44.7 to the first gather of layer 2 at 68.5, 23.8 us for 20.7: +3.1. Two terms failed here, of about the same size, and both go on into layer 2.

**The first is the cover term.** It took one meeting for 0.76 us from [rows 8], in which VectorE had two instructions beside one GpSimd difference of 0.99. In the changed kernel one meeting costs up to 2.0 us (2.60 for 0.58), since affine 0 is held for two differences in a row, and it falls on the first input, where PE has no slack at all. e1 prices the meetings at 3.2 us and e6 at 3.4, where 1.0 was taken; the upper bound of 7.6 held it, the choice near the lower end did not. The Trainium skill, SBUF — State Buffer, section Who interferes with whom, says that a VectorE instruction with two SBUF inputs contends with a GpSimd instruction that reads SBUF. 2.60 us beside 2.57 agrees; the 0.76 of [rows 8] was a meeting with one short difference and no price for one with two.

**The second is the passes' saving.** It was put at 2.8 us a layer from their pace alone; measured are 1.4 in layer 1 and 1.7 in layer 2, since the first pairs of a part follow by 0.57 to 0.77 us and not by 0.45.

The wait at mlpT 3 was 0.65 us, where 1.3 was forecast. GpSimd was not full: it was busy for 14.5 of the 20 us from 38.7 on, where the forecast had 85% (VectorE 19.2), and its adj 7 was ready at 61.2, near the 57.7 of the walk and far from the 70.3 of the slower rival.

*Layer 2*: -1.7 forecast, 68.5 to 86.5 is 18.1, as before: 0.0. Against the 1.7 that the gathers save stand 1.04 us for s_lo (0.5 forecast, without edges as its cause) and 0.86 at conv 2 1 (0.7). e5 takes away the first, and D falls by 0.9. The hole of 0.78 at convT 1, just ahead of layer 2, was not seen.

*GRU*: 0 forecast (to +1.0), +1.0 against core 6, +0.7 on the median core. The bound held, the value did not: "no work changes" is no reason for no cost, since the orders alone are worth 0.6 (e13).

The sum that the runs give, from the ratios: before to e13, the start alone, -2.3 us; e13 to e7, the orders, +3.5; e7 to after, the split, +1.0; together +2.2. The split's +1.0 is -3.1 of passes, +3.4 of collisions (e6 to after) and a rest of 0.7 for high and low parts that come late or push other work back; no run measures that rest by itself. In the orders of before, without collisions, the rest is larger: e14 is 1.4 over e13 with 2.7 saved, so 4.1, the place of mlpT 3 in it. The orders of the change do hide helper work, by some 3.4 us, and cost 3.5.

Beside the forecast's terms: start -2.9, measured -2.3; passes -5.6, measured -3.1; collisions +1.0, measured +3.4; everything else (3.3 of stalls less 0.6 in the MLP, so +2.7), measured 3.5 + 0.7 = +4.2. The misses are 0.6, 2.5, 2.4 and 1.5, the 7.0 us between -4.8 and +2.2. All are on the same side, and that is where the chances were wrong: each rival was one term gone bad. The covers rival had the mechanism and, with 1.0 + 2.0 us, nearly the size of its term; its 173.0 is 5 us short through the other three. The clock rival looked at 10 to 16 us, where nothing fell; it did fall at 45 to 51 us on four cores (core 1):

```profile
45.00:48.00 3.00, 2.09 (x5) 1.53 (x6) 3.00 (x18) 1.18 (x4) 1.59 (x3) 0.67 0.53 172
48.00:51.00 3.00, 3.00 (x10) 2.09 (x10) 2.82 (x15) 2.13 (x6) 1.55 (x4) 0.76 0.03 5
```

Their passes of layer 1 took 13.0 to 13.3 us for 12.3, but stage C 21.9 to 22.0 for 21.7: worth 0.1 to 0.3 us here, as PE waited for others anyway.

Not settled is which single moves of the orders make the 3.5 us: e8, e9 and e12 tried three places, and none of them is it. The intervals of two ratios together leave each difference here uncertain by 0.7 to 1 us, and the rest of 0.7 is no larger than that; the stage lengths of the table, which repeat from core to core within 0.3 us in B to D but for e8, carry the argument.

## What to carry to other kernels

Price an order as its own term: put the old order behind a new start (e13) before the two are judged together, since here the start alone was worth 1.3% and the new order took it all. When helper work is moved to GpSimd, look for each instruction of VectorE with two SBUF inputs beside it, and for the one at a stage's start first; the same work 8 us and more earlier (e6) took 4.0 us out of stages B to D. What it put into stage A, 0.8 us longer in e6, is hardly beyond the spread of kernels that are alike there (30.5 to 31.1). A step moved a little (e2) may only meet the next victim. And price a split product with the starts of its parts, not by the pace of an unbroken row alone.

## What the runs showed of the hardware that was not expected

- Blocking goes both ways and lasts a whole instruction or two of the other engine: affine 0 at 2.60 us for 0.58 beside two differences; GpSimd's difference of 128x256 at 2.94 for 0.74 beside VectorE's four conversions to fp8 with one SBUF input each (2.49 us). Memsets on GpSimd, as long together as the differences, leave affine 0 at 0.61.
- What a fall of TensorE's clock costs depends on who is the bound. In the changed kernel four cores were at 1.2 GHz for a part of 45 to 51 us, in layer 1, where PE waited for others, and their stage C was 0.1 to 0.3 us longer. In e10 the granted clock was 0.50 from 87 to 90 us (core 1) behind the hole of 3.24 us, at the start of the GRU, where PE is the bound, and E took 89.8 to 91.0 us where e9 has 89.2 to 89.7.
- Rounded passes of 128x512 follow by 0.23 us in an unbroken row, but two of them take 0.57 to 0.77 us where a part of a gather begins, and the overlapping records show no hole for most of it.
